# Attention's prelude: the first stack in halves, issued by two engines

## What was changed

The first group of heads takes another way into the stacks. ScalarE makes the high parts in halves of 512 tokens, and VectorE the low parts in halves, between the two memsets of ones rather than ahead of both. The first item's stack is moved in halves too, as 24 transfers rather than 12: SyncE issues the queries' transfers, ScalarE the keys', and each issues those of the high parts as soon as the high parts of that half are there, ahead of those of the low part. The second item's stack stays in whole transfers, also shared between the two engines. TensorE waits for the first half's transfers, runs the 8 scores that need only these, waits for the second half's, and runs the other 13; its wait for the memsets comes after the scores. Later groups are stacked by SyncE alone as before, with the counts of `s_split` lowered by six.

```diff
+    s_begin, s_begin_hi, s_begin_lo = (sem(f"{name}_{n}") for n in ("begin", "begin_hi", "begin_lo"))
...
+    def sides(eng):
+
+        return (((qh, qs, 0), (qh, qs, 1), (ql, qs, 2)) if eng is nc.sync else ((kh, ks, 0), (kh, ks, 2), (kl, ks, 1)))
+
+    def first(eng, c):
+        cols = slice(c * QC, (c + 1) * QC)
+        for x, to, r in sides(eng):
+            if x in (qh, kh):
+                eng.wait_ge(s_begin_hi, 2 * c + 2)
+            else:
+                eng.wait_ge(s_begin_lo, 2 * c + 2)
+            for a in range(HP):
+                eng.dma_start(to[0][HD * r:HD * r + HD, a, cols].bitcast(F32), x[HD * a:HD * a + HD, cols].bitcast(F32)
+                              ).then_inc(s_st[0] if c else s_begin, 16)
+
+    def third(eng):
+        for x, to, r in sides(eng):
+            for a in range(HP):
+                eng.dma_start(to[1][HD * r:HD * r + HD, a, :].bitcast(F32), x[64 + HD * a:64 + HD * a + HD, :].bitcast(F32)
+                              ).then_inc(s_st[1], 16)
...
-                sp.wait_ge(s_split, i * 6 + 6)
+                sp.wait_ge(s_split, i * 6)
...
-            stack(0, 0)
-            stack(0, 1)
+            first(nc.sync, 0)
+            first(nc.sync, 1)
+            third(nc.sync)
...
-                pool.wait_ge(s_split, i * 6 + 2)
+                pool.wait_ge(s_split, i * 6 - 4)
...
+            pe.wait_ge(s_begin, 16 * DMAS)
+            for u in range(N_AHEAD):
+                if u == len(S1_UNITS[0]):
+                    pe.wait_ge(s_st[0], 16 * DMAS)
+                score1(0, u)
             pe.wait_ge(s_init, 6)
-            pe.wait_ge(s_st[0], 16 * DMAS)
-            for u in range(N_AHEAD):
-                score1(0, u)
             turn(0, 0)
...
-            for x, hi in ((q_all, qh), (k_all, kh)):
-                nc.scalar.activation(hi[:, :], x[:, 0, :], ACT.Copy).then_inc(s_split, 1)
+            for c in range(NH):
+                part = slice(c * QC, (c + 1) * QC)
+                for x, hi in ((q_all, qh), (k_all, kh)):
+                    nc.scalar.activation(hi[:, part], x[:, 0, part], ACT.Copy).then_inc(s_begin_hi, 1)
+            first(nc.scalar, 0)
+            first(nc.scalar, 1)
+            third(nc.scalar)
             rows(0, 0, 0)
...
-            dve.wait_ge(s_split, 2)
-            for x, hi, lo in ((q_all, qh, ql), (k_all, kh, kl)):
-                for c in range(2):
-                    part = slice(c * QC, (c + 1) * QC)
-                    nc.vector.tensor_tensor(lo[:, part], x[:, 0, part], hi[:, part].bitcast(F32),
-                                            ALU.subtract).then_inc(s_split, 1)
-            for p in range(2):
+            def ones(p):
                 nc.vector.memset(ks[p][3 * HD:P, :, :].bitcast(F32), 1.0).then_inc(s_init, 1)
+
+            ones(0)
+            for c in range(NH):
+                part = slice(c * QC, (c + 1) * QC)
+                for j, (x, hi, lo) in enumerate(((q_all, qh, ql), (k_all, kh, kl))):
+                    dve.wait_ge(s_begin_hi, 2 * c + j + 1)
+                    nc.vector.tensor_tensor(lo[:, part], x[:, 0, part], hi[:, part].bitcast(F32), ALU.subtract
+                                            ).then_inc(s_begin_lo, 1)
+            ones(1)
             dve.wait_ge(s_init, 6)
```

## The computation

```python
scores = jnp.einsum('bsnh,btnh->bnst', k, q) / math.sqrt(HEAD_SIZE)
ones = jnp.ones_like(scores)
scores = jnp.triu(scores) + -10000.0 * jnp.tril(ones, k=-1)
attn = jax.nn.softmax(scores, axis=2)
out = jnp.einsum('bnkq,bknh->bqnh', attn, v)
```

## The kernel as it stood

| what | value |
|---|---|
| median of 3 runs | 2103.91 us (2103.58 to 2105.08) |
| the profiled execution: its own time, its span | 2101.41 us, 2099.7 us |
| mean granted clock of TensorE | 0.945 |
| busy, share of the span: TensorE matmuls | 1881.8 us, 90% |
| VectorE | 1147.8 us, 55% |
| ScalarE | 793.7 us, 38% |
| GpSimd | 484.8 us, 23% |
| transfers issued by hardware queue | 66256 packets, 187.71 MB, 29.2% of 16 engines' span |

### Its profile

How to read it: one execution, slowest core, us unless ns; L and a number is a source line. 1 busy time by engine, 2 the same in 40 slices (tenths; PEclk the granted TensorE clock), 3 DMA queues, 4 the chain that set the end, 5 groups by cost and what they waited for, 6 DMA issues and landing times. The chain is left out here.

```text
span 2099.7 us, 26136 instructions
## 1 busy us (share of the span) xinstructions
PE 1881.8 (90%) x8776; PEld 1321.9 (63%) x8776; DVE 1147.8 (55%) x2604; ACT 793.7 (38%) x1519; POOL 484.8 (23%) x624
## 2 busy tenths in 40 slices
PE   6996999999865999669978999998989999999996
PEld 4564555554745777437865555554758888888885
DVE  5566666666675454364336666665764444444443
ACT  2243666666062555232004666665052112121110
POOL 0002234432502333100002344333501111111110
PEclk8987999999986999889997999999989999999998
DMA  7103344343462666771013343433330000000002
GB/s 283 61 1 83 85 95 113 84 114 82 181 245 70 211 214 213 287 285 45 1 25 71 87 112 85 113 83 105 158 141 1 30 31 31 31 0 30 31 1 81
DMA packets 72621, 209.75 MB, mean 100 GB/s; under 512 B 19120, under 2 KB 19760, under 8 KB 67632
## 3 DMA queue, kind: packets, MB, share of 16 engines
q1 hardware_dynamic: 66256, 187.71, 29.2%
q0 software_dynamic: 6240, 20.45, 2.9%
HBM read 113.48 MB, written 35.65 MB: 71 GB/s over the span
## 5 line engine op out<-in xcount | busy, mean ns | idle before, releaser
L1040 ACT ACTIVATE at_pt<-bank 128x512 f32<-128x512 f32 (+3 forms) x768 | 323.0, 496 | 208.3 <-PE bank L969 208.1
L1076 DVE CUSTOM_DVE_ANT_0 bank<-bank,neg_row 128x128 f32<-128x128 f32 (+3 forms) x512 | 241.3, 513 | 218.5 <-PE bank L934 218.5
L969 PE MATMUL bank<-at_qs,at_ks 128*128 128x512 f32 (+3 forms) x768 | 266.0, 386 | 28.8 <-ACT at_pt L1040 26.3
L959 PE MATMUL bank<-at_pt,at_ve 128*64 128x512 f32 (+3 forms) x1536 | 290.9, 500 | 0.0
L934 PE MATMUL bank<-at_ks,at_qs 96*128 96x512 f32 (+3 forms) x768 | 241.1, 372 | 36.2 <-DMA at_ks<-at_kh 33.0
L969 PEld LDWEIGHTS bank<-at_qs,at_ks 128*128 128x128 f32 x768 | 138.7, 190 | 172.4 <-issue 74.8
L869 POOL TENSOR_SCALAR_AFFINE_SELECT at_pt<-at_pt 128x256 f32<-128x256 f32 x256 | 110.1, 431 | 457.0 <-ACT at_pt L1040 455.2
L1907 PE MATMUL bank<-h_l1b_hi,ffn_whi 128*128 128x512 f32 x512 | 200.5, 392 | 8.1 <-DVE h_l1b_lo L2037 8.1
L1907 PE MATMUL bank<-h_l1b_lo,ffn_whi 128*128 128x512 f32 x512 | 200.3, 391 | 0.0
L1907 PE MATMUL bank<-h_l1b_hi,ffn_wlo 128*128 128x512 f32 x512 | 200.1, 391 | 0.0
L2049 POOL TENSOR_TENSOR ffn_hidlo<-ffn_hid,ffn_hidhi 128x512 fp32r<-128x512 f32 x64 | 82.6, 1290 | 475.7 <-ACT ffn_hidhi L1956 475.7
(11 more groups left out here) (317 smaller groups left out, 3303.7 us busy)
## 6 DMA issues: line engine op xcount, KB each, us to landing
moe_wo<-in_L_ffn_wo SPq DMA_DIRECT2D x39, 512.0 KB, 4.1
at_qs<-at_qh SPq DMA_DIRECT2D x128, 128.0 KB, 2.3
at_ks<-at_kh SPq DMA_DIRECT2D x128, 128.0 KB, 2.4
wmod<-in_L_wmod SPq DMA_DIRECT2D x12, 1024.0 KB, 11.2
at_ks<-at_kl SPq DMA_DIRECT2D x64, 128.0 KB, 2.4
at_qs<-at_ql SPq DMA_DIRECT2D x64, 128.0 KB, 2.4
k_l<-inverse SPq DMA_DIRECT2D x64, 128.0 KB, 2.7
moe_wi<-in_L_ffn_wi SPq DMA_DIRECT2D x8, 1024.0 KB, 8.0
```

The costliest lines, as they stand in the source:

```text
L959: mm = nc.tensor.matmul(POD[64 * a:64 * a + 64, at:QC], ve[p][:, tb, a, :], pt[s % PTS][:, a, at:QC], start=(tb == 0), stop=(tb == 4 * c + 3))
L969: nc.tensor.matmul(PS2[u % 3][:, at:QC], ks[p][:, a, tb * P:(tb + 1) * P], qs[p][:, a, c * QC + at:(c + 1) * QC], start=True, stop=True).t ...
L1040: nc.scalar.activation(pt[s % PTS][:, a, at:QC], PS2[u % 3][:, at:QC], ACT.Exp).then_inc(s_exp, 1)
L1076: nc.vector.tensor_tensor_reduce(out=here, in0=here, in1=t.neg_row[:, QC - n:QC], scale=-1.0, scalar=3e38, op0=ALU.add, op1=ALU.min, accum ...
```

## Timing with the edit

The kernel now needs 0.69% less time.

The changed kernel takes 2089.57 us (median of 5 runs, 2086.28 to 2094.98) where the kernel before takes 2103.91: a ratio of 0.9931, 95% interval 0.9918 to 0.9944, 14.3 us less. The profiled execution took 2087.07 us, with a span of 2085.3.

The account below looks back on a forecast made before the run. The prediction took TensorE's wait for the first stack in each attention's prelude to set the end: 2 x 6.3 = 12.6 us, less about 0.6 for colliding transfers, so 2103.9 - 12 = 2092 us, range 2086 to 2100.

Parts of the forecast that it names:

- The wait sets the end, and all behind it shifts: Prelude of each attention: nothing else runs while TensorE waits for the first stack, so an earlier first score shifts everything after.
- When the first score starts: Prelude of the first attention: first score moves from 170.40 to about 164.1, 6.3 us earlier; the same gap in the second.
- No new wait for the second half: After the first score: second half lands about 3.8 us later, before VectorE reaches it at 4.7 us, so no wait.
- Collisions: Both preludes: transfers colliding take about 0.6 us off the 12.6 us gain.
- One shared issuer: Prelude transfers: both queues share one issuer, pairs still take 1.23 us, time about 2103 us; no separate chance given.

## Afterwards

### Why the prediction was right, and where it was not

The forecast was 2092 us, 12 us faster; 2089.57 was measured, 14.3 faster. The main cause is that TensorE's wait at the start of each attention became shorter: its first score starts 6.8 us after the prelude's first Copy, where it started 14.3 us after it. About half of these 7.5 us is that the first transfer is issued earlier (1.18 us after that Copy, not 4.79), and half that the first score follows sooner after the first issue (5.61 us, not 9.52), since twelve transfers of 64 KB, issued by two engines, have to land first and not twelve of 128 KB, issued by one. All but a little of it reaches the end of the prelude: ScalarE's first rows, its first copy of turned maxima into the stack, start 7.41 and 7.01 us earlier in the two attentions, 14.42 in all, and the profiled spans differ by 14.4.

- **The wait sets the end, and all behind it shifts.** This held to within the spread of the runs: nothing later gave the gain back.
- **When the first score starts.** Forecast 6.3 us earlier, measured 7.5 (14.31 to 6.79, and to 6.72). Two terms were too long. ScalarE was thought to issue only after its four half Copies, 2.3 us after the start; its queue issued at 1.18 us, when the first two Copies were done, while the last Copy ran from 1.58 to 2.19 us. Its last transfer of the first half was so issued about 0.85 us earlier than forecast. And a half transfer lands 2.1 us after its issue, where 2.5 had been allowed.
- **No new wait for the second half.** The forecast had it land 3.8 us after the first score and VectorE come to it 4.7 us after, 0.9 us to spare. It left out that TensorE must first compute a score of that half, which VectorE can take 0.83 us after TensorE starts it. TensorE started it 3.95 and 4.43 us after the first score, so that VectorE just did not wait in the first attention and waited 0.44 us in the second. The step came out nearly right, with next to nothing to spare.
- **Collisions.** The forecast took off 0.6 us in all, without a working. From first score to first rows the changed kernel takes 10.92 and 11.40 us against 10.81 and 10.82 before, 0.7 us in all, most of it VectorE's 0.44 us of idle time in the second attention. That the two figures are close is luck, and that this loss comes from colliding transfers was not tested.
- **One shared issuer.** The counter-case was that two queues share one issuer, so that nothing is gained. It does not hold: SyncE's first four half transfers took 2.51 us beside ScalarE's issues (2.75 in the second attention), 0.63 to 0.69 each, and SyncE alone paid 0.63; one shared issuer would have taken twice that.
- **What the forecast had missed is that the second issuer pays little without the halves, and the halves nothing without the second issuer.** With whole transfers SyncE alone already keeps the DMA engines 0.89 busy, at 204 GB/s. With the keys' transfers given to ScalarE and nothing else changed, the engines were 0.98 busy at 219 GB/s, the first score came at 14.9 us, and the kernel took 2106.64 us beside 2103.49: no gain. With halves issued by SyncE alone the engines were 0.39 busy at 98 GB/s, since an issue takes 0.63 us for 64 KB as for 128 KB; the first score came at 10.2 us, but VectorE then waited 4.24 us for the second half, and the kernel took 2105.72 us. Together, the two issuers bring half transfers up to 203 GB/s, about what whole ones had, and TensorE needs half the bytes before it begins. The Trainium skill ("DMA: Bandwidth & Descriptors", "Issuing engines are not separate DMA queues") says that issuing from several engines saves only the time to initiate a transfer, which is usually small beside the transfer. The first part agrees with these runs, 0.98 busy and no gain; the second does not fit 64 KB within SBUF here, where an issue took 0.63 us, a transfer landed 2.1 us after it, and one issuer kept the engines only 0.39 busy.
- **The early start.** Issuing the high parts' transfers before the low parts are made is worth 5.2 us of the 14.42: with each half held back until its low parts were there the first transfer was issued at 3.7 us and the first score came at 9.3, and the kernel took 2095.83 us. The two attentions lose 2.5 and 2.8 us each by it.

The counter-case, then, was about the right question and named the wrong resource. With whole transfers on two queues, but with the high parts still ahead of the low parts, only 3.93 us of the prelude's gain were left, and the kernel took 2101.40 us (ratio 0.9989, 0.9975 to 1.0004). For whole transfers on two queues the limit is the rate of the DMA engines (0.96 to 0.98 busy), not the issuer. For the halves of the changed kernel it is not: the engines were 0.64 busy until the first score, which came when ScalarE had issued its six transfers, the last 3.5 us after the first, and that one had landed, 2.1 us later.

One thing stays open. In both kernels with whole transfers on two queues the transfers of the second item (the next two heads' stack) moved beside those that the first score waits for: by the first score 1.96 MB (keys' transfers given to ScalarE, nothing else) and 2.06 MB (whole transfers, high parts first) had moved, where it was 1.70 MB before. Estimated from their rates of 195 and 194 GB/s, this cost about 1.3 and 1.9 us in the first attention, and about 1.4 and 1.3 in the second. Without it the second issuer alone might have gained some 1.5 us in the two attentions, and whole transfers some 7 of 14.42. No run held the second item back.

### What to carry to other kernels

Before giving transfers to a second queue, look at the DMA engines' busy share in that stretch. Here, at 0.9, a second queue added next to nothing (204 to at most 219 GB/s) and each transfer landed later; at 0.4 the issuing was what to double. Making the first transfers smaller paid here only where the rate in bytes was kept, so smaller pieces and a second issuer belonged together, and the second piece has to land, and be computed on, before the consumer of the first is done. What a queue issues next shares the engines with what is still awaited, so look too at what the second queue reaches early. When parts of a change need each other, undoing them one at a time gives shares that add up to more than the whole; here two of the three each took back most of the gain.

### What was not expected of the hardware

- Transfers within SBUF of 32 partitions x 4 KB ran at 204 and 208 GB/s with one queue issuing (the 16 DMA engines 0.89 and 0.91 busy) and at 211 to 219 GB/s with two (0.96 to 1.00).
- At that limit it is the issue that gets longer: about 0.62 us for one whole transfer with one queue, up to 1.27 us with two. The transfers of both engines landed later, 4.8 to 5.3 us after issue in the first prelude of the kernel with whole transfers on two queues, against 2.4 with SyncE alone.
- ScalarE's queue issued a transfer at 158.24 us while its own Copies, which stand ahead of it in the program, were still running (the last from 158.64 to 159.25).
